# Column attention: extra VectorE and TensorE operations placed one per half group

## The edit

The order of the instructions on TensorE and VectorE is changed; every operation, its operands and its waits stay as they are. On TensorE the products of the projection and the turn and spread of the row sums move ahead of the row sums of the first half or to another group. On VectorE the copy of the row sums moves from the end of group 0 to between the inverses and the maxima of group 1, and the widening, weighing and residual stay at the ends of groups 1, 2 and 3. The store of the second query/key product (`keep(g, 1)`) moves from the end of group 1 to the middle of group 3 of an odd sequence. SyncE, GpSimd and ScalarE keep their order:

```diff
--- before.py
+++ after.py
@@ -1913,18 +1913,21 @@
             for q in range(SEQS):
                 for G in range(4):
                     before = (q, G - 1) if G else (q - 1, 3)
+                    g = (q + 3) // 2
                     scores(q, G, 0)
+                    if G == 0 and g < PAIRS:
+                        product(g, 0 if q % 2 else 2)
+                    if G == 2 and q >= 1:
+                        spread(q - 1)
                     if before[0] >= 0:
                         row_sums(*before, 0)
+                    if G == 1 and q >= 1:
+                        turn(q - 1)
                     scores(q, G, 1)
-                    g = (q + 3) // 2
-                    if 1 <= g < PAIRS:
-                        if q % 2 and G <= 1:
-                            product(g, G)
-                        if q % 2 == 0 and G == 0:
-                            product(g, 2)
-                    if q >= 1 and G >= 1:
-                        (turn, spread, project)[G - 1](q - 1)
+                    if G == 2 and q % 2 and g < PAIRS:
+                        product(g, 1)
+                    if G == 3 and q >= 1:
+                        project(q - 1)
                     if before[0] >= 0:
                         row_sums(*before, 1)
                     if q == SEQS - 1 and G == 1:
@@ -2020,18 +2023,21 @@
             for q in range(SEQS):
                 for G in range(4):
                     before = (q, G - 1) if G else (q - 1, 3)
-                    for h in range(2):
-                        if before[0] >= 0:
-                            inverses(*before, h)
-                        maxima(q, G, h)
-                    if q >= 1:
-                        (take, widen, weigh, residual)[G](q - 1)
                     g = (q + 3) // 2
-                    if 1 <= g < PAIRS:
-                        if q % 2 and G <= 1:
-                            keep(g, G)
-                        if q % 2 == 0 and G == 0:
-                            keep(g, 2)
+                    if before[0] >= 0:
+                        inverses(*before, 0)
+                    if G == 1 and q >= 1:
+                        take(q - 1)
+                    maxima(q, G, 0)
+                    if G == 3 and q % 2 and g < PAIRS:
+                        keep(g, 1)
+                    if before[0] >= 0:
+                        inverses(*before, 1)
+                    maxima(q, G, 1)
+                    if G == 0 and g < PAIRS:
+                        keep(g, 0 if q % 2 else 2)
+                    if G >= 1 and q >= 1:
+                        (widen, weigh, residual)[G - 1](q - 1)
             inverses(SEQS - 1, 3, 0)
             inverses(SEQS - 1, 3, 1)
             take(SEQS - 1)
```

## The program it belongs to

```python
Q = (X @ Wq + bq).reshape(N, heads, L, dh) * scale      # N=16, heads=16, L=256, dh=8
K = (X @ Wk + bk).reshape(N, heads, L, dh)
V = (X @ Wv + bv).reshape(N, heads, L, dh)
scores = einsum('neax,nebx->neab', Q, K)
A = softmax(scores, axis=2)          # over the index a
Out = einsum('neab,neax->neax', A, V)  # V weighed by the row sums of A
x = x + Out.reshape(N, L, H) @ Wo + bo   # X above is layernorm(x)
```

## The kernel as it stood

| | us |
|---|---|
| time, median of 3 runs (lowest, highest) | 1765.33 (1762.49, 1766.63) |
| time of the profiled execution | 1770.82 |
| its span in the trace | 1769.0 |
| PE busy in the span | 1683.6 (95%) |
| DVE busy | 1341.4 (76%) |
| ACT busy | 1307.5 (74%) |
| POOL busy | 1121.7 (63%) |
| first and last maxima of column attention | 839.0, 1097.7 |

### One profiled run, no edit

One profiled execution on the slowest core, in us unless ns is written; L12 is line 12 of the kernel. 1 busy time (PEld: TensorE's weight loads), 2 busy tenths in 40 slices (PEclk: granted clock), 3 DMA queues, 4 the chain that ended last, 5 costly groups with the idle time before them and its releaser, 6 DMA issues. The chain is left out here.

```text
span 1769.0 us, 43496 instructions
## 1 busy us (share of the span) xinstructions
PE 1683.6 (95%) x15560; PEld 1093.5 (62%) x15560; DVE 1341.4 (76%) x2369; ACT 1307.5 (74%) x4472; POOL 1121.7 (63%) x1012
## 2 busy tenths in 40 slices
PE   8998899999989999998999999899999989999999
PEld 5664677775657777554344444577776557777655
DVE  5555898984778989456788887889885688898654
ACT  5445788887358888745899999788887538888863
POOL 5555899992579999603212221799995278999730
PEclk9999999999999999999899999999999999999999
DMA  3001111103011110202655552211102102110111
GB/s 90 2 2 42 25 32 26 26 20 87 13 39 27 28 28 18 70 1 38 130 92 101 97 96 46 60 26 31 26 20 55 51 1 55 26 32 20 43 31 42
DMA packets 67310, 74.90 MB, mean 42 GB/s; under 512 B 13381, under 2 KB 50969, under 8 KB 65049
## 3 DMA queue, kind: packets, MB, share of 16 engines
q1 hardware_dynamic: 67096, 72.13, 19.2%
HBM read 28.08 MB, written 10.49 MB: 22 GB/s over the span
## 5 line engine op out<-in xcount | busy, mean ns | idle before, releaser
L536 POOL TENSOR_TENSOR rsum<-pa,pb 128x512 f32<-128x512 f32 x256 | 325.6, 1293 | 65.4 <-DVE pa L452 35.2
L908 ACT ACTIVATE ffn_prob<-sc,ffn_nmax 128x128 f32<-128x128 f32 x928 | 327.6, 387 | 4.8 <-DVE ffn_nmax L824 4.8
L993 POOL TENSOR_TENSOR ffn_prob<-ffn_prob,ffn_rden 128x512 f32<-128x512 f32 x256 | 265.6, 1059 | 52.2 <-DVE ffn_rden L839 44.6
L545 POOL TENSOR_TENSOR rsum<-rsum,ffn_rnt 128x512 f32<-128x512 f32 x256 | 261.9, 1045 | 10.8 <-ACT ffn_rnt L930 8.5
L462 DVE TENSOR_TENSOR pb<-proj,tab 128x512 f32<-128x512 f32 x236 | 161.8, 686 | 89.0 <-ACT rn L506 88.5
L908 ACT ACTIVATION_READ_ACCUMULATOR ffn_prob<-sc,ffn_nmax 128x1 f32 x928 | 210.4, 227 | 0.0
L442 PE MATMUL pt<-ident,rsum 128*128 128x128 f32 x960 | 154.0, 283 | 10.0 <-POOL rsum L545 7.3
L824 DVE TENSOR_REDUCE ffn_nmax<-sc 128x4 f32<-128x512 f32 x232 | 148.6, 682 | 12.9 <-PE sc L723 10.0
L442 PEld LDWEIGHTS pt<-ident,rsum 128*128 128x128 f32 x960 | 100.7, 140 | 91.2 <-ACT ffn_ptb L916 70.5
L473 DVE TENSOR_REDUCE ffn_ss<-rn 128x16 f32<-128x1024 f32 x128 | 154.6, 1208 | 0.0
L452 DVE TENSOR_TENSOR pa<-proj,tab 128x512 f32<-128x512 f32 x236 | 150.8, 680 | 0.0
(11 more groups left out here) (322 smaller groups left out, 4318.1 us busy)
## 6 DMA issues: line engine op xcount, KB each, us to landing
ffn_v<-ffn_v SPq DMA_DIRECT2D x128, 128.0 KB, 2.3
column_ks<-qk_parts SPq DMA_DIRECT2D x64, 128.0 KB, 4.1
rn<-Y SPq DMA_DIRECT2D x32, 128.0 KB, 2.3
qk_parts<-column_hi SPq DMA_DIRECT2D x64, 64.0 KB, 1.6
qk_parts<-column_lo SPq DMA_DIRECT2D x64, 64.0 KB, 1.6
column_qs<-qk_parts SPq DMA_DIRECT2D x32, 128.0 KB
column_qs<-qk_parts SPq DMA_DIRECT2D x64, 64.0 KB
rn<-Y SPq DMA_DIRECT2D x32, 127.5 KB, 2.4
```

The lines of the kernel that those rows point to most:

```text
L536: pool.tensor_tensor(K.sm[:, r, w], K.m1[:, r, w], K.m2[:, r, w], ALU.add).then_inc(S.f_sum, 1)
L545: pool.tensor_tensor(heads(K.sm[:, r, w]), heads(K.sm[:, r, w]), K.rnt[:, r, w * HEADS:(w + 1) * HEADS].unsqueeze(2).broadcast_to([P, HEAD ...
L908: ins = act.activation(K.prob[:, r, e, k], score_banks(i)[e][:, tokens(k)], ACT.Exp, bias=K.nmax[:, r, e, k:k + 1], accum_out=K.den[:, r, ...
L993: pool.tensor_tensor(K.prob[:, r, e], K.prob[:, r, e], K.rden[:, r, e].unsqueeze(2).broadcast_to([P, 4, P]), ALU.mult).then_inc(S.f_pn, 1)
```

## Forecast, written ahead of the run

ScalarE's exponentials, fed by a loop with TensorE and VectorE, were taken to set the pace in steady column attention. 1765.3 - 10 (less bunching on VectorE) + 17.4 (late keys) gave about 1772 us, range 1759 to 1781.

## On the chip

Run time went up by 1.5%.

| | before | after |
|---|---|---|
| time, median of 4 runs each (lowest, highest), us | 1764.86 (1762.49, 1766.63) | 1791.31 (1788.88, 1793.45) |
| ratio to before (95% interval) | | 1.015 (1.0132 to 1.0169) |
| time and span of the profiled execution, us | 1770.82, 1769.0 | 1793.45, 1791.7 |

The account below looks back on a forecast made before the run.

Parts of the forecast that it names:

- The stall: After odd sequences 1 to 11, the late store makes GpSimd's reordered keys 2.9 us late, six times, 17.4 us.
- The gain of 10 us from spreading VectorE's extra work: In steady column attention, undoing the bunching on VectorE wins 10 of about 17 us, some 0.6 us a sequence.
- The loads: Key loads, issued later behind the writes, slip by some 5 us, within their slack.

## Afterwards

### Why the forecast of slower held, and its size did not

**The main cause.** The late store of the second query/key tile costs the 26 us. It moved from the end of group 1 to the middle of group 3 of six odd sequences. GpSimd works in program order and has the reorder of the next sequence's keys behind the splits of that tile, so the first scores of the next sequence come after a pause of 2.78 us on TensorE. With the store and its product alone put back, the kernel took 1764.97 us (ratio to before 0.9997); with them alone moved in the kernel before, 1800.34 us. With both as late as in the changed kernel, but with GpSimd's reorder and SyncE's loads put ahead of the work that waits for the late store, it took 1767.95 us: it is the order of the work behind the store that makes its lateness dear. That GpSimd keeps its order is what the Trainium skill states in "PSUM — Partial Sum Buffer", section "Engine vs sequencer instructions": GpSimd's queue is strictly first in, first out. The trace agrees: moved ahead of the wait for the store, the reorder of already loaded keys ran at once, and the pause at that place vanished.

**The stall, forecast at 2.9 us each and 17.4 us in all: right in its mechanism, a tenth low in its size.** The forecast had the store of an odd sequence begin so late that the reordered keys came 2.9 us after the next scores could start. The chain on GpSimd, 4.6 us from the store's start to the reordered keys, was as long after the change (942.84 to 947.43 us). From the copy of the row sums in an odd sequence to the next copy it took 3.3 us more (19.62 us with the clock kept up, 16.31 with the store put back), which makes 19.2 us in all by the medians 1784.15 and 1764.97.

**The clock, absent from the forecast: some 7 us.** The sum took TensorE to go on after the pause as it had worked before it, and gave no reason. It did so after one of six pauses. After the others its clock fell to half: in one of them it was granted 0.53 over 6.5 us, row sums took 1.88 us instead of 1.03, and ScalarE stood idle for another 1.9 to 2.2 us. With extra matmuls in the pause the clock stayed up and the kernel took 1784.15 us instead of 1791.31, though the pause before ScalarE was still 2.59 us long. A stretch with a fallen clock took 21.69 us, one without 19.60, so a fall costs 2.1 us; the difference of 7.2 us is worth some three or four falls, an estimate from these two numbers. The executions other than the profiled one, the slowest of four, then had fewer than five falls, which fits their granted clocks over the whole kernel (0.988 to 0.990 against 0.986).

**The gain of 10 us from spreading VectorE's extra work (the copy and the stores) out: not there.** This is the step that failed. The forecast put down ScalarE's idle time of 0.59 us behind the copy of the row sums to the copy, which waited 0.82 us, and took more than half of ScalarE's idle time for winnable. With the store back, the rest of the change left the kernel as fast as before (1764.97 us), not 10 us faster. With the spread back too, so that the copy and the other moved operations are all that is left, it took 1763.78 us, 2.2 us less than before (0.7 to 6.4 by the interval). None of that is in the steady sequences, which had the lengths of before (16.43 and 15.77 us against 16.41 and 15.75): the copy no longer waited, and VectorE waited 0.92 us for the next scores in its stead. The product had been moved ahead of those scores on TensorE, and on VectorE the product's store and the copy still followed one another with one inverse between them, so the work was shifted more than spread out. VectorE's wait was for TensorE, and TensorE's weight loads for scores in turn wait for ScalarE's exponentials (40.6 us in 87 waits in the trace of the kernel before): the idle time belongs to the loop of the three. Which part of the loop would have to be shortened stays open, as no run shortens TensorE's work between two scores. The spread, moved ahead of the first row sums, met a widening that wasn't done (0.51 us); it cost 0.38 us in each even sequence and gave back 0.12 in each odd one.

**The loads, forecast to slip by 5 us "within their slack": true only by luck, behind the stall.** The forecast had SyncE issue the loads of an odd sequence's queries and keys behind the late writes, at no cost. With GpSimd's order mended the kernel still took 1782.29 us, as TensorE waited for late queries at the starts of the odd sequences, 10.0 us in six waits, and the clock fell after three of them. With SyncE's loads put ahead of the late writes as well it took 1767.95 us. The stall had lengthened the sequences and so given the loads time.

**The sum.** 1765 + 19 (stall) + 7 (clock) + 0 (VectorE's work spread out) is 1791. The three terms are differences from one median to the next, so that they add up is no proof of its own; what shows them is the run behind each. The forecast had 1765 + 17 - 10, 1772 us.

### What to carry to other kernels

Before an operation is moved later, follow what it releases through the program order of every engine behind it: here a store with slack of its own stood ahead of a reorder and of loads that had none, on GpSimd and on SyncE. When a pause of TensorE is forecast, add what the work behind it costs at half clock, as an item of its own. And idle time on an engine that waits in a loop of several is not yet a gain: take one wait away, and look whether it comes back at the next instruction, as it did here.

### What the runs showed of the hardware

A pause of 2.78 us on TensorE was followed by a fall of the granted clock five times of six in one trace of the changed kernel and six of six with the late store alone; the same pause, behind the same work, may or may not cost it. With GpSimd's order mended, the clock fell behind waits of 1.51, 2.32 and 2.49 us and stayed up behind waits of 1.16, 1.25 and 1.30 us. Ten matmuls that nobody reads, 2.58 us long, put into the pause, kept the clock at full speed and made the kernel some 7 us faster. Behind one pause the granted clock was 0.53 over 6.5 us, of which TensorE was busy for 6.47.
